# Routing weights turned over in 32x32 blocks on VectorE and ordered by the write to DRAM, instead of transposed by TensorE

**Profiler page.** How to read it: one execution, slowest core, us unless ns; L and a number is a source line. 1 busy time by engine, 2 the same in 40 slices (tenths; PEclk the granted TensorE clock), 3 DMA queues, 4 the chain that set the end, 5 groups by cost and what they waited for, 6 DMA issues and landing times.

```text
span 384.1 us, 6177 instructions
## 1 busy us (share of the span) xinstructions
PE 364.5 (95%) x1754; PEld 285.4 (74%) x1754; DVE 283.1 (74%) x770; ACT 247.1 (64%) x469; POOL 250.8 (65%) x287
## 2 busy tenths in 40 slices
PE   8369999989999999999999999999999999999995
PEld 5244587766868878878888888888878887888883
DVE  5898467466799669676966895598669866967663
ACT  4799766456947675857686577647575757655551
POOL 4687866537968666765766586568656856666562
PEclk9859999999999999999999999999999999999999
DMA  7792000000786951892399039914971695189401
GB/s 224 150 191 42 1 2 0 2 2 14 201 177 156 211 107 34 203 213 51 68 222 208 18 85 222 181 28 106 216 152 29 162 210 102 34 198 212 85 0 30
DMA packets 27627, 43.70 MB, mean 114 GB/s; under 512 B 2813, under 2 KB 8128, under 8 KB 27592
## 3 DMA queue, kind: packets, MB, share of 16 engines
q1 hardware_dynamic: 26856, 42.10, 52.2%
q10 hardware_dynamic: 736, 1.18, 1.0%
HBM read 40.64 MB, written 2.64 MB: 113 GB/s over the span
## 4 chain that ended last, share of the span: by engine, by line
PE 82%; ACT 5%; DVE 3%; issue 2%; POOL 1%; POOLq 0%; DVEq 0%; ACTq 0%
PE bank L1524 23%; PE bank L1526 22%; PE bank L1525 22%; ACT xn_all L662 2%; PE bank L1459 2%; PE bank L1508 2%; PE bank L1407 2%; ACT h_all L654 2%; PE bank L1429 1%; PE bank L1435 1%; PE bank L1412 1%; PE bank L1520 1%; PE bank L1365 1%; PE bank L1544 1%; PE bank L1500 1%
## 5 line engine op out<-in xcount | busy, mean ns | idle before, releaser
L590 POOL TENSOR_TENSOR act_lo<-gu_raw,act_hi 128x512 fp32r<-128x512 f32 x127 | 164.7, 1304 | 89.6 <-ACT act_hi L774 82.4
L1179 DVE TENSOR_TENSOR bank<-gu_raw,bank 128x512 f32<-128x512 f32 x125 | 86.2, 691 | 62.5 <-ACT gu_raw L781 34.8
L774 ACT ACTIVATE act_hi<-gu_raw 128x512 fp32r<-128x512 f32 x128 | 80.4, 628 | 55.2 <-DVE gu_raw L1200 45.3
L781 ACT ACTIVATE gu_raw<-bank 128x512 f32<-128x512 f32 x128 | 75.2, 588 | 45.4 <-PE bank L1526 45.2
L1524 PE MATMUL bank<-h_hi,w_hi 128*128 128x512 f32 x254 | 103.6, 408 | 0.7 <-DVE gu_raw L1200 0.6
L1526 PE MATMUL bank<-h_hi,w_lo 128*128 128x512 f32 x254 | 100.7, 396 | 0.0
L1525 PE MATMUL bank<-h_lo,w_hi 128*128 128x512 f32 x254 | 100.5, 396 | 0.0
L1524 PEld LDWEIGHTS bank<-h_hi,w_hi 128*128 128x128 f32 x254 | 47.9, 188 | 13.2 <-DVE gu_raw L1200 1.6
L1526 PEld LDWEIGHTS bank<-h_hi,w_lo 128*128 128x128 f32 x254 | 47.8, 188 | 11.4
L1525 PEld LDWEIGHTS bank<-h_lo,w_hi 128*128 128x128 f32 x254 | 47.8, 188 | 9.8
L1524 PE MATMUL bank<-act_hi,w_hi 128*128 128x512 f32 x128 | 51.1, 399 | 0.1
(11 more groups left out here) (197 smaller groups left out, 510.1 us busy)
## 6 DMA issues: line engine op xcount, KB each, us to landing
scan_in<-kept_w SPq DMA_DIRECT2D x16, 512.0 KB, 13.1
route_own<-kept_w SPq DMA_DIRECT2D x16, 512.0 KB, 14.0
x_all<-kept_w SPq DMA_DIRECT2D x14, 512.0 KB, 6.0
rows_room<-kept_w SPq DMA_DIRECT2D x14, 512.0 KB, 9.8
gu_raw<-_L_ffn_gate_up_proj_dram SPq DMA_DIRECT2D x4, 512.0 KB, 9.6
rows_room<-kept_w SPq DMA_DIRECT2D x8, 256.0 KB, 7.5
out_dram<-dn_raw SPq DMA_DIRECT2D x15, 128.0 KB, 2.3
x_all<-in_L_attn_x_dram ACTq DMA_DIRECT2D x8, 128.0 KB, 4.8
```

Source lines behind the costliest of these rows:

```text
L590: g.tensor_tensor(act_lo[:, p % 4, :], act4[:, p % 4, :], act_hi[:, p % 4, :].bitcast(F32), ALU.subtract).then_inc(lo_done, 1)
L774: a.activation(act_hi[:, slot, :], act4[:, slot, :], ACT.Identity).then_inc(hi_done, 1)
L781: a.activation(silu_g[:, q % 3, :], bank[:, GATE_B[p % 2], :], ACT.Silu).then_inc(silu_done, 1)
L1179: v.tensor_tensor(bank[:, UP_B[p % 4], :], silu_g[:, q % 3, :], bank[:, UP_B[p % 4], :], ALU.mult).then_inc(gated_done, 1)
```

**Timings so far.**

| what | value |
|---|---|
| median time, 3 executions | 385.86 us |
| profiled execution: time, span of its trace | 385.85 us, 384.1 us |
| busy over the span: TensorE, VectorE, ScalarE, GpSimd | 95%, 74%, 64%, 65% |
| window 209 to 242 us (about one batch): TensorE, VectorE, ScalarE, GpSimd busy | 33.00, 25.03, 21.70, 22.18 us of 33.00 |
| the same window: granted TensorE clock, share of the DMA engines | 1.00, 0.57 |
| idle time of TensorE between 130 and 380 us put down to a wait | 0.6 us, once, near the end |
| chain of waits that ended last, share of TensorE | 82% |
| VectorE pass that forms the weights, 128x160 | 0.31 us |

**Computes.**

```python
# x: 8 batches x 512 tokens x 128; 32 real experts of inner width 64, 8 zero experts; K = 6
h = layernorm(x) * (1 + ca) + sa
x = x + ga * state_space_block(h)            # a scan over 512 tokens
h = layernorm(x) * (1 + cb) + sb             # the experts' input, below called x
scores = softmax(h @ classifier.T)           # 40 experts
topk_idx = top_k(scores + bias, 6)
w_full = zeros(T, 40); w_full[t, topk_idx] = scores[topk_idx] * 2.5
zero_w = w_full[:, 32:].sum(-1)              # zero experts hand their input on
out = h * zero_w
for e in range(32):
    gate, up = split(h @ Wgu[e].T, 2)
    out += w_full[:, e] * (silu(gate) * up @ Wd[e].T)
return x + gb * out
```

**Patch.** For batch 0 nothing changes. For batches 1 to 7 the four transposes on TensorE at pair 11 and the 33x512 copy on ScalarE are gone. At pair 9 VectorE, between forming `weight` and summing the zero experts, turns the 128x(4x32) expert columns over in 32x32 blocks into `weight_turned` (experts on partitions within each quarter of 32 partitions). The store becomes five writes on SyncE's queue: one for each quarter, of 128 pieces of 32 floats, and one of 512 single floats for the row of zero experts. The loads from `kept_w` wait for all five and are otherwise the same. The waits on PSUM's shared bank that the removed steps set are replaced by waits on older events.

```diff
@@ buffers
+        weight_turned = sb("weight_turned", [P, NT, E_R])
...
+        QUAD = 32
+        TURNED = 16 * (1 + P // QUAD)
+        def kept(n):
+            return 16 + TURNED * n
@@ SyncE
             def spread_weights(n, par):
-                sp.wait_ge(weight_t_done, n + 1)
-                sp.dma_start(kept_w[par], weight_t).then_inc(weight_kept, 16)
-                sp.wait_ge(weight_kept, (n + 1) * 16)
+                if n == 0:
+                    sp.wait_ge(weight_t_done, 1)
+                    sp.dma_start(kept_w[par], weight_t).then_inc(weight_kept, 16)
+                else:
+                    sp.wait_ge(weight_done, n + 1)
+                    for quad in range(P // QUAD):
+                        to = kept_w[par, 1:1 + E_R, :].rearrange("e (j q t) -> q e j t", j=NT, q=P // QUAD)[quad]
+                        sp.dma_start(to, weight_turned[quad * QUAD:(quad + 1) * QUAD, :, :]).then_inc(weight_kept, 16)
+                    sp.dma_start(kept_w[par, 0, :].rearrange("(j t) -> t j", j=NT), weight[:, :, 0], allow_slow_non_contiguous=True).then_inc(weight_kept, 16)
+                sp.wait_ge(weight_kept, kept(n))
@@ ScalarE
             def prepare_weights(n):
                 act.wait_ge(weight_mm, n + 1)
-                wait(act, weight_kept, n * 16)
...
-                    if has_next and p == 11:
-                        prepare_weights(c + 1)
@@ VectorE
             def prepare_weights(n):
                 after(n)
-                wait(dve, weight_mm, n)
+                if n == 1:
+                    dve.wait_ge(weight_mm, 1)
                 mark(v.scalar_tensor_tensor(out=weight[:, :, 1:1 + E_T], ...))
...
+                if n > 0:
+                    dve.wait_ge(weight_kept, kept(n - 1))
+                    v.transpose(weight_turned[:, :, :], weight[:, :, 1:1 + E_R])
                 v.tensor_reduce(weight[:, :, 0], weight[:, :, 1 + E_R:1 + E_T], AX, ALU.add).then_inc(weight_done, 1)
@@ TensorE
             def prepare_zt(n):
...
-                if not isinstance(n, int) or n > 1:
-                    pe.wait_ge(weight_t_done, n)
-                else:
-                    wait(pe, shifted_done, n)
+                wait(pe, shifted_done, n)
+                wait(pe, out_ready, n - 2)
...
             def prepare_weights(n):
                 pe.wait_ge(weight_done, n + 1)
-                if isinstance(n, int) and n == 0:
-                    pe.wait_ge(shifted_done, 1)
-                elif isinstance(n, int) and n == 1:
-                    pe.wait_ge(shifted_done, 2)
-                else:
-                    pe.wait_ge(out_ready, n - 1)
+                pe.wait_ge(shifted_done, 1)
...
             def transpose_down(c, weights, values):
-                pe.wait_ge(weight_t_done, weights)
...
-                    if has_next and p == 11:
-                        prepare_weights(c + 1)
```

**Estimate beforehand.** The prediction took TensorE to bound the kernel, so work off its queue shortens the run: seven batches of 0.43 us give 3.0 us, all else hidden, so 385.86 - 3.0 = 382.9 us, range 381.9 to 385.2.

**Outcome.** New time over old: 1.060, so slower.

The changed kernel takes 409.67 us (median of 4 executions, 407.34 to 410.87) against 385.87 us before: 1.060 times as long, with a 95% interval of 1.056 to 1.065. The profiled execution took 407.34 us and has a span of 405.6 us, 21.5 us more than the 384.1 us of before. It is the shortest of the four: the other three have spans of 407.9 to 409.1 us and mean granted clocks of 0.961 to 0.965, where the profiled one has 0.974.

What follows compares the result with a forecast made beforehand.

Steps and rivals of the forecast that it cites:

- TensorE's pace and the saving: TensorE, busy for all 33.00 us of a batch, sets the pace; four transposes removed save 0.43 us in each of seven batches.
- VectorE's pass: Turning the weights over on VectorE adds 0.3 us a batch, counted as nothing because VectorE is busy 25 of 33 us.
- The landing of the single floats: On SyncE's queue, 512 single floats behind four writes land in 5 to 8 us; load back 0.6 us earlier to 2.4 later.
- The slack: Between the first load back landing at about 232.4 us and its weights' use at 235.95: 3.5 us, said to cover lateness.
- the prediction's rows: Timeline of one batch before: weights complete at 220.80 us, first load back issued at 226.38, weights used at 235.95.
- The other side: Single floats over 10 us, weights 2 us late, TensorE dry about 1 us a batch: near 390 us; slower had chance 0.14.

**Why the prediction was wrong.**

**Main cause.** The write of the zero experts' row, 512 single floats packed into 2 KB of DRAM, is confirmed only long after it has been sent. SyncE's queue waited for it 61.8 us in seven batches, 8.8 us each, where it waited 9.0 us in all for the one store of the kernel before. The weights come back from DRAM that much later, VectorE waits 35.3 us for them and TensorE 19.4 us. With that one write left out and all else kept, the kernel took 383.17 us against 409.67 us with it.

**TensorE's pace and the saving: right.** The prediction said that TensorE is the limit, that the four transposes cost it 0.43 us in each of seven batches, and that 3.0 us would come off. That holds once the weights are in time: with the write of the row left out, the time was 0.9922 of the kernel before (0.9903 to 0.994), 2.8 us by the medians of 385.98 and 383.17 us; with the row written in pieces of four floats it was 0.9905 (0.9871 to 0.994).

**VectorE's pass: right.** Turning the weights over in 32x32 blocks was estimated at 0.3 us from another pass over 128x160, and counted as nothing. It measures 0.31 us, and the 2.8 us saved with the row left out show that it is hidden.

**The landing of the single floats: the step that failed.** The prediction took 5 to 8 us for all five writes, from a load of 128 single floats into SBUF that had landed after 4.7 us, and so had the first load back go out between 0.6 us earlier and 2.4 us later than before, within a slack of 3.5 us. Over the seven batches the load went out 11.3 to 14.0 us after the weights were ready instead of 5.2 to 5.7 us. The load that the estimate came from was of the other direction and to another kind of place: a load that puts one float on each partition says nothing of single floats that are written next to each other in DRAM. With the floats written 64 bytes apart, in a tensor of their own, the wait for as many writes of the same size was 1.5 us a batch and the time 382.0 us, so an estimate by number and size of the pieces could not have found it.

**The slack: too wide.** The 3.5 us came from a load that lands after 6.0 us. VectorE waits for both loads of a group, though, and wherever it waited in the changed kernel, it used the weights 7.4 to 8.8 us after the first of the two went out. In the batch of the prediction's rows they were used 9.57 us after it (226.38 to 235.95), so with some 7.6 us needed the slack was about 2 us. In the same batch of the changed kernel the load went out 8.4 us later than before and VectorE waited 6.68 us. The top of the predicted range, 2.4 us later, would have used all of it up. With the four stores joined into one, the load went out about 3 us later than before, and VectorE waited 17.0 us in seven batches for its weights.

**The other side, named but priced too low.** The prediction's way to slower was this one, single floats that take over 10 us, with a price of 390 us: weights 2 us late, TensorE dry for about 1 us a batch. The weights were 5.0 us late at VectorE (35.3 us in seven batches), TensorE was dry for 2.8 us a batch (19.4 in seven), and a second cost was missing altogether: soon after a dry stretch of 1.75 us the granted clock fell to 0.50 and the matmuls followed each other at 0.43 us instead of 0.23 for some 3.4 us, and over the batches the lower granted clock cost an estimated 5.0 us. Waits and clock less the saving, 19.4 + 5.0 - 3.0 = 21.4 us, account for the 21.5 us between the two spans.

**How the writes are held up.** What the runs show is a late confirmation and not a slow transfer: in one batch the DMA engines' share was 0.00 for the last 8.3 us before the load. The Trainium skill says in DMA: Bandwidth & Descriptors, in the section "Anatomy of one DMA — SWDGE (gpsimd) path", that most of a transfer's fixed time of about 2 us is the wait until the target memory has confirmed the last byte, and that DRAM is the slowest there. The stores of this case go out on SyncE's queue; the trace agrees in kind, and in size with the waits of 1.2 to 1.5 us of the runs without packed single floats, while the packed row took 8.8 us, so here the measurement decides. The same page of the Trainium skill names 512 bytes, under "Specifications", as the size below which the DMA engines read, modify and write. Being small alone did not cost the 7 us: stores of 512 pieces of 128 bytes together with 512 single floats, 64 or 512 bytes apart, completed in 1.4 to 1.5 us behind the last issue.

**What stays open.** That the memory handles the partial writes to one stretch of DRAM one behind the other fits all six runs, but was not seen itself. The single floats that were written apart also went to a tensor of their own; packed single floats in such a tensor were not tried. Pieces of four floats in the same 2 KB cost nothing extra (a wait of 1.2 us a batch), single floats there 6.6 to 8.8 us, so the delay is not in proportion to the number of pieces; where between four bytes and sixteen it begins was not tried. The runs with the floats apart, with the order within the row changed, and with the four stores joined into one are single executions, each with seven batches in it.

**What to carry to other kernels.**

When a layout change is left to the write to DRAM, look at which neighbouring bytes the small pieces share, not only at their number: 512 single floats packed together held a completion up by 7 us, while as many floats 64 bytes apart in another tensor, or four to a piece, left the wait at the 1.2 to 1.5 us of any other store here. Price a store with a store of the same direction and pattern, or else give it a range far wider than a load's landing time. Count the slack up to the landing of everything that the consumer waits for, both loads here, and not of one. And where a late wait makes TensorE run dry, add the time at the lower clock that can follow to the dry time itself; here it was about a quarter of it.

**What the runs showed of the hardware.**

A store can be complete for the DMA engines and still unconfirmed for long: here their share was 0.00 for 8.3 us before the semaphore came. Its lateness depended on the addresses: 8.8 us for 512 floats side by side, 6.6 us with the same floats in another order in the same 2 KB, 1.5 us with the floats 64 bytes apart in another tensor. A pause of 1.75 us on TensorE was followed, from 1.0 us after the restart, by some 3.4 us at the lower granted clock, 0.50: matmuls of 512 columns 0.43 us apart instead of 0.23. Not in each of the seven batches was a pause followed by this: between 110 and 380 us the clock was lower only from about 176.6, 251.7 and 337.0 us, behind pauses of 2.68, 1.75 and 2.75 us; a pause of 2.74 us that ended at 137.28 was not followed by a lower clock.
